# Layer 0 of a CIN tower: 19 matmuls a block in place of 21, with shift 19 held three times in one chunk

### Which function is being tuned?

```python
def _cin_layer(X0, Xi, W, b):
    H = W.shape[0]
    F0_, Fi = (X0.shape[1], Xi.shape[1])
    Wr = W.reshape(H, F0_, Fi)
    return jnp.einsum('hjk,bjd,bkd->bhd', Wr, X0, Xi) + b[None, :, None]
...
X0 = embedded_features          # (B, 39, 16)
Ws = [(W0, b0), (W1, b1), (W2, b2)]
Xi = X0
res = []
for W, b in Ws:
    Xi = _cin_layer(X0, Xi, W, b)
    res.append(Xi.sum(axis=2))
...
h = jnp.concatenate([z, dense_ctx], axis=1)
h = jnp.maximum(h @ W_top1 + b_top1, 0.0)
h = jnp.maximum(h @ W_top2 + b_top2, 0.0)
y = h @ W_top3
```

### What was edited?

The 20 shifts now stand in six chunks of 117 or 128 rows and a last one. The input stands on 128 rows (three times and 11 rows more), and chunks 1, 2, 4 and 5 use the 11 rows beyond 117 for pieces of shift 18; chunk 3 takes its shifts in pieces from two places, because some of its rows give way to the rest of shift 18's weights. The last chunk holds shift 19 three times in its 117 rows. On 39 of these rows (64 to 102) VectorE writes the low part of the product over the high part in the same tile, and the weights of the chunk are low, high, high; one matmul then stands for the three. The weights are put in these places by DMAs at the start, 13 for each of the two weight arrays in place of one. A block's shifted rows take 26 DMAs (3, 4, 4, 5, 4, 4 and 2 for the seven chunks) where they took 20, and the copies of the input 3 where they took 2.

```diff
@@ -61,12 +61,45 @@
 Z2_AT = {i: range(13 * i, 13 * i + 13) for i in range(3)}
 
 
-def shifts0(c):
-    return range(3 * c, min(3 * c + 3, SHIFTS))
+REST = CHUNKS0 - 1
+EXTRA = P - ROWS0
+EXTRA_AT = {1: 18, 2: 21, 4: 28, 5: 29}
+LOW_ROWS = slice(64, 64 + NF)
+def loads0(c):
+    if c == REST:
+        return (0, 19, P - 19), (P - 19, 11, ROWS0 - P + 19)
+    pieces = []
+    for i in range(3):
+        s = 3 * c + i
+        if s == 10:
+            pieces += [(i * NF, s, 32), (i * NF + 32, 11, 7)]
+        elif s == 11:
+            pieces += [(i * NF, s, 29), (i * NF + 29, 11, 10)]
+        else:
+            pieces.append((i * NF, s, NF))
+    if c in EXTRA_AT:
+        pieces.append((ROWS0, EXTRA_AT[c], EXTRA))
+    return pieces
 
 
 def rows0(c):
-    return NF * len(shifts0(c))
+    return P if c in EXTRA_AT else ROWS0
+MOVED_WEIGHTS = (
+    (0, 3, 0, 3, 71), (71, 3, 32, REST, 7), (78, 3, 78, 3, 29), (107, 3, 11, REST, 10),
+    (0, REST, NF, REST, NF), (NF, REST, NF, REST, NF), (2 * NF, REST, NF, REST, NF),
+    (ROWS0, 1, 0, REST, EXTRA), (ROWS0, 2, 21, REST, EXTRA),
+    (ROWS0 + 1, 4, 2 * NF + 29, 3, 10), (ROWS0 + 3, 5, NF + 32, 3, 7),
+)
+W0_LOADS = 2 + len(MOVED_WEIGHTS)
 
 
 def terms_before(c, chunks):
...
@@ -222,7 +257,7 @@
 
         def shifted_count(k):
 
-            return 16 * sum(len(shifts0(i % CHUNKS0)) for i in range(k % SLOTS, k + 1, SLOTS))
+            return 16 * sum(len(loads0(i % CHUNKS0)) for i in range(k % SLOTS, k + 1, SLOTS))
 
         def group_of(n, p, c, q):
             return 2 * (STEPS * n + CHUNKS * p + c) + q
...
@@ -243,8 +278,8 @@
                 else:
                     sp.wait_ge(s_x0rows[g % 2], x0_rows_count(g))
                 cols = slice(blk * COLS, (blk + 1) * COLS)
-                for i in range(1, 3):
-                    sp.dma_start(x0[g % 2][i * NF:(i + 1) * NF, cols], x0[g % 2][0:NF, cols]).then_inc(s_x0full[m % 2], 16)
+                for i, n in ((1, NF), (2, NF), (3, EXTRA)):
+                    sp.dma_start(x0[g % 2][i * NF:i * NF + n, cols], x0[g % 2][0:n, cols]).then_inc(s_x0full[m % 2], 16)
 
             def store_rows(g, fields):
                 sp.wait_ge(s_gathered[g % 2], 16 * NF * ((g + 1) // 2))
...
@@ -261,21 +296,28 @@
                 if k == 0:
                     sp.wait_ge(s_x0first, 2)
                 elif c == 0:
-                    sp.wait_ge(s_x0full[m % 2], 32 * ((m + 1) // 2))
+                    sp.wait_ge(s_x0full[m % 2], 48 * ((m + 1) // 2))
                 if k >= SLOTS:
                     sp.wait_ge(s_prods, k - SLOTS + 1)
-                for i, s in enumerate(shifts0(c)):
-                    sp.dma_start(x0_shifted[i * NF:(i + 1) * NF, k % SLOTS, :],
-                                 x0[g % 2][s:s + NF, blk * COLS:(blk + 1) * COLS]).then_inc(s_shifted[k % SLOTS], 16)
+                for r, s, n in loads0(c):
+                    sp.dma_start(x0_shifted[r:r + n, k % SLOTS, :],
+                                 x0[g % 2][s:s + n, blk * COLS:(blk + 1) * COLS]).then_inc(s_shifted[k % SLOTS], 16)
+
+            def load_w0(raw, name):
+                for c in (slice(0, 3), slice(4, REST)):
+                    sp.dma_start(raw[0:ROWS0, c, :], t[name][:, c, :]).then_inc(s_w0, 16)
+                for row, c, row0, c0, n in MOVED_WEIGHTS:
+                    sp.dma_start(raw[row:row + n, c, :], t[name][row0:row0 + n, c0, :]).then_inc(s_w0, 16)
 
             sp.dma_start(ids[:, 0, :], t["ids"][0:GROUP, :]).then_inc(s_ids0, 16)
-            sp.dma_start(w0_raw, t["w0"]).then_inc(s_w0, 16)
-            sp.dma_start(w0_mirror, t["w0_mirror"]).then_inc(s_w0, 16)
             sp.dma_start(ident[:], t["ident"]).then_inc(s_const, 16)
             sp.dma_start(own[:], t["own_row"]).then_inc(s_const, 16)
             sp.dma_start(bias0[:], t["b0"]).then_inc(s_const, 16)
             sp.dma_start(bias1[:], t["b1"].to_broadcast([P, H])).then_inc(s_const, 16)
             sp.dma_start(bias2[:], t["b2"]).then_inc(s_const, 16)
+            sp.wait_ge(s_w0zero, 2)
+            load_w0(w0_raw, "w0")
+            load_w0(w0_mirror, "w0_mirror")
             sp.dma_start(w1_raw[:, 0:NF, :], t["w1"]).then_inc(s_w1, 16)
             sp.dma_start(ids[:, 1:GROUPS, :],
                          t["ids"][GROUP:B, :].rearrange("(g p) f -> p g f", p=P)).then_inc(s_ids, 16)
...
@@ -444,15 +486,14 @@
 
             def repeat_rows(part, fields):
                 act.wait_ge(s_first[part], 16 * (fields.stop - fields.start))
-                act.activation(rows.rearrange("p (i f) d -> p i f d", f=NF)[:, :, fields, :],
+                act.activation(rows[:, 0:ROWS0, :].rearrange("p (i f) d -> p i f d", f=NF)[:, :, fields, :],
                                gathered[0][0:BLOCK, fields, :].unsqueeze(1).to_broadcast(
                                    [BLOCK, 3, fields.stop - fields.start, D]), ACT.Copy).then_inc(s_rows, 1)
 
             def load_shifted(k):
                 act.wait_ge(s_x0first, 2)
-                for i, s in enumerate(shifts0(k)):
-                    act.dma_start(x0_shifted[i * NF:(i + 1) * NF, k, :],
-                                  x0[0][s:s + NF, 0:COLS]).then_inc(s_shifted[k], 16)
+                for r, s, n in loads0(k):
+                    act.dma_start(x0_shifted[r:r + n, k, :], x0[0][s:s + n, 0:COLS]).then_inc(s_shifted[k], 16)
 
             def high(m, c):
                 k = CHUNKS0 * m + c
...
@@ -612,8 +654,9 @@
                 k = CHUNKS0 * m + c
                 dve.wait_ge(s_high, k + 1)
                 dve.wait_ge(s_prods, k + 1)
-                r = rows0(c)
-                dve.tensor_tensor(prods_lo[k % 2][0:r, :], prods[k % 2][0:r, :], prods_hi[k % 2][0:r, :].bitcast(F32),
+                r = LOW_ROWS if c == REST else slice(0, rows0(c))
+                out = prods_hi if c == REST else prods_lo
+                dve.tensor_tensor(out[k % 2][r, :], prods[k % 2][r, :], prods_hi[k % 2][r, :].bitcast(F32),
                                   ALU.subtract).then_inc(s_low, 1)
 
             def split_x1(m):
...
@@ -646,17 +689,21 @@
                             scalar=x0_t[n % 2][:, 2 * p + q, j:j + 1], in1=bias1[:] if begin else total,
                             op0=ALU.mult, op1=ALU.add).then_inc(s_acc, 1)
 
+            dve.memset(w0_raw[96:P, :, :], 0.0).then_inc(s_w0zero, 1)
+            dve.memset(w0_mirror[96:P, :, :], 0.0).then_inc(s_w0zero, 1)
             dve.memset(dense[:], 0.0).then_inc(s_zeroed, 1)
             dve.memset(wt1_dense[:], 0.0).then_inc(s_zeroed, 1)
             for i in range(2):
                 dve.memset(x0_t[i][:, :, NF:NP2], 1.0).then_inc(s_zeroed, 1)
             dve.wait_ge(s_const, 16 * 5)
             dve.tensor_tensor(own_part[:], own[:, 0:PART], own[:, PART:TILE], ALU.add).then_inc(s_own, 1)
-            dve.wait_ge(s_w0, 32)
+            dve.wait_ge(s_w0, 2 * 16 * W0_LOADS)
             dve.tensor_tensor(w0_raw, w0_raw, w0_mirror, ALU.add).then_inc(s_w0sum, 1)
             dve.wait_ge(s_w0sum, 1)
             dve.wait_ge(s_w0hi, 1)
             dve.tensor_tensor(w0_lo[:], w0_raw, w0_hi[:].bitcast(F32), ALU.subtract).then_inc(s_w0lo, 1)
+            dve.wait_ge(s_w0lo, 1)
+            dve.tensor_copy(w0_hi[0:NF, REST, :], w0_lo[0:NF, REST, :].bitcast(F32)).then_inc(s_w0rest, 1)
             dve.wait_ge(s_w1hi, 1)
             for i, fields in enumerate(FIELDS):
                 dve.wait_ge(s_w1ps, i + 1)
...
@@ -706,7 +753,7 @@
             def turn_first(i):
                 for k in range(D // 2):
                     d = i * D // 2 + k
-                    ins = pe.transpose(parts[i][0:ROWS0, k * BLOCK:(k + 1) * BLOCK], rows[:, :, d],
+                    ins = pe.transpose(parts[i][:, k * BLOCK:(k + 1) * BLOCK], rows[:, :, d],
                                        ident[0:BLOCK, 0:BLOCK])
                 ins.then_inc(s_firstturned, 1)
 
...
@@ -729,11 +776,12 @@
                     pe.wait_ge(s_z0, m)
                 r = rows0(c)
                 pe.wait_ge(s_high, k + 1)
-                pe.matmul(ps_x1[:], w0_hi[0:r, c, :], prods_hi[k % 2][0:r, :], start=(c == 0), stop=False)
-                pe.matmul(ps_x1[:], w0_lo[0:r, c, :], prods_hi[k % 2][0:r, :], start=False, stop=False)
+                if c != REST:
+                    pe.matmul(ps_x1[:], w0_hi[0:r, c, :], prods_hi[k % 2][0:r, :], start=(c == 0), stop=False)
+                    pe.matmul(ps_x1[:], w0_lo[0:r, c, :], prods_hi[k % 2][0:r, :], start=False, stop=False)
                 pe.wait_ge(s_low, k + 1)
-                pe.matmul(ps_x1[:], w0_hi[0:r, c, :], prods_lo[k % 2][0:r, :], start=False,
-                          stop=(c == CHUNKS0 - 1)).then_inc(s_l0, 1)
+                pe.matmul(ps_x1[:], w0_hi[0:r, c, :], (prods_hi if c == REST else prods_lo)[k % 2][0:r, :],
+                          start=False, stop=(c == REST)).then_inc(s_l0, 1)
 
             def layer1(n, p, c):
                 w = len(FIELDS[c]) * H
...
```

(30 more changed lines are left out.)

### What does the profiler show before the change?

One profiled execution on the slowest core, in us unless ns is written; L12 is line 12 of the kernel. 1 busy time (PEld: TensorE's weight loads), 2 busy tenths in 40 slices (PEclk: granted clock), 3 DMA queues, 4 the chain that ended last, 5 costly groups with the idle time before them and its releaser, 6 DMA issues.

```text
span 1327.6 us, 22844 instructions
## 1 busy us (share of the span) xinstructions
PE 1265.9 (95%) x6318; PEld 1031.6 (78%) x6318; DVE 1003.4 (76%) x2962; ACT 939.0 (71%) x3078; POOL 954.8 (72%) x988
## 2 busy tenths in 40 slices
PE   2599999999999999999999999999999999999997
PEld 1477777887888888888888888888888888888776
DVE  2089789868896789958896698967898689867870
ACT  3167778668886778867886678857887578866781
POOL 7788789857896788857897678867889245544562
PEclk9699999999999999999999999999999999999998
DMA  6245656655665466645666466645556546653441
GB/s 235 39 105 113 118 129 142 129 100 116 132 130 108 92 133 136 136 90 108 143 130 126 87 132 134 130 91 109 124 125 133 111 97 140 129 116 77 92 92 28
DMA packets 107707, 153.95 MB, mean 116 GB/s; under 512 B 57672, under 2 KB 63056, under 8 KB 107324
## 3 DMA queue, kind: packets, MB, share of 16 engines
q0 software_dynamic: 28416, 86.47, 35.3%
q1 hardware_dynamic: 78852, 65.55, 18.6%
q10 hardware_dynamic: 312, 0.48, 0.1%
HBM read 10.22 MB, written 0.00 MB: 8 GB/s over the span
## 4 chain that ended last, share of the span: by engine, by line
PE 82%; POOL 7%; ACT 4%; SPq 4%; issue 2%; DMA 1%; DVE 0%; POOLq 0%; DVEq 0%
PE part L752 20%; PE part L756 19%; PE part L753 19%; POOL gathered L327 6%; PE ps_top L775 5%; PE ps_x L732 3%; PE ps_misc L766 3%; PE ps_x L735 3%; PE ps_x L733 3%; ACT terms L500 2%; SPq L255 2%; PE ps_top L787 2%; ACT pair_sums L482 1%; SPq L268 1%; PE ps_top L796 1%
## 5 line engine op out<-in xcount | busy, mean ns | idle before, releaser
L500 ACT ACTIVATE terms<-part,x_t 128x128 f32<-128x128 f32 x2560 | 702.0, 407 | 273.2 <-PE part L756 270.0
L644 DVE SCALAR_TENSOR_TENSOR terms<-part,x_t,terms 128x128 f32<-128x128 f32 x2304 | 643.1, 343 | 140.9 <-PE part L756 131.1
L752 PE MATMUL part<-w_hi,x_hi 128*128 128x512 f32 (+1 forms) x1280 | 510.6, 399 | 5.6 <-DVE terms L644 5.1
L756 PE MATMUL part<-w_hi,x_lo 128*128 128x512 f32 (+1 forms) x1280 | 498.3, 389 | 0.0
L753 PE MATMUL part<-w_lo,x_hi 128*128 128x512 f32 (+1 forms) x1280 | 497.7, 389 | 0.0
L327 POOL DMA_INDIRECT gathered<-in_tbl,ids x312 | 355.9, 1141 | 72.1 <-issue 58.1
L752 PEld LDWEIGHTS part<-w_hi,x_hi 128*128 128x128 f32 x1280 | 241.1, 188 | 68.5 <-DVE terms L644 18.4
L756 PEld LDWEIGHTS part<-w_hi,x_lo 128*128 128x128 f32 x1280 | 240.8, 188 | 51.3 <-DVE x_lo L621 0.3
L753 PEld LDWEIGHTS part<-w_lo,x_hi 128*128 128x128 f32 x1280 | 241.6, 189 | 46.5
L348 POOL TENSOR_TENSOR terms<-terms 128x640 f32<-128x640 f32 x128 | 200.5, 1578 | 42.2 <-DVE prods L608 32.1
L608 DVE TENSOR_TENSOR prods<-x_shifted,x 117x512 f32<-117x512 f32 (+1 forms) x224 | 162.3, 725 | 16.6 <-DMA x_shifted<-x 16.2
(11 more groups left out here) (58 smaller groups left out, 871.5 us busy)
## 6 DMA issues: line engine op xcount, KB each, us to landing
terms<-terms POOLq DMA_DIRECT2D x128, 640.0 KB
x_shifted<-x SPq DMA_DIRECT2D x634, 78.0 KB
gathered<-in_tbl,ids POOLq DMA_INDIRECT x312, 2.3
x<-x SPq DMA_DIRECT2D x62, 78.0 KB
x<-gathered SPq DMA_DIRECT2D x273, 8.0 KB
pair_sums<-in_w SPq DMA_DIRECT2D x1, 2496.0 KB, 10.0
w<-in_w SPq DMA_DIRECT2D x1, 2496.0 KB
wt<-in_wt SPq DMA_DIRECT2D x1, 768.0 KB
```

What stands on the lines that cost most here:

```text
L500: ins = act.activation(terms[p][q][:, unit(i), :], part[:, k * H:(k + 1) * H], ACT.Copy, scale=x0_t[n % 2][:, 2 * p + q, j:j + 1])
L644: dve.scalar_tensor_tensor(out=total, in0=parts[group_of(n, p, c, q) % PARTS][:, k * H:(k + 1) * H], scalar=x0_t[n % 2][:, 2 * p + q, j:j ...
L752: pe.matmul(out, hi, w1_hi[:, f, :], start=True, stop=False)
L756: pe.matmul(out, lo, w1_hi[:, f, :], start=False, stop=True).then_inc(s_part, 1)
```

### What were the times without the change?

| | |
|---|---|
| time, median of 3 runs | 1328.62 us (1328.47 to 1329.74) |
| profiled execution, its own time | 1329.43 us |
| its span | 1327.6 us |
| mean granted TensorE clock | 0.985 of full speed |
| busy: TensorE, VectorE, ScalarE, GpSimd | 95%, 76%, 71%, 72% of the span |
| last of the first group's gathers landed | about 53 us |
| first and last layer-1 matmul start | 77.85 us and 1291.07 us, so 37.9 us a block and 152 us for four |

### Faster or slower?

New time over old: 1.127, so slower.

| | before | after |
|---|---|---|
| time, median | 1328.86 us (1328.47 to 1329.74) | 1497.17 us (1489.3 to 1506.9) |
| ratio to before | | 1.127 (1.120 to 1.134) |
| span of the profiled execution | 1327.6 us | 1492.6 us |
| TensorE busy, matmuls | 1265.9 us, 6318 | 1286.8 us, 6254 |
| mean granted TensorE clock | 0.985 | 0.938 |

The account below looks back on a forecast made before the run. The prediction took TensorE to bound the kernel where the change acts, busy 159.53 of 160 us. Its terms summed as 1328.6 - 14.4 + 3.3 = 1317.5 us, range 1313 to 1324.

Parts of the forecast that it names:

- Its rival: Strongest way to slower: store-block issues take nearer 1 us, slots run dry by about 4 us per group, 1341 us; slower 0.07.
- the price of an issue: SyncE's queue in the main loop: 0.785 us each, 155 issues per four blocks, some 122 of about 152 us; keeps up.
- the lead of five slots: In the block that also stores rows, 64 issues take 50 us against 38; the five slots ahead must cover this.
- Two matmuls less a block: Main loop on TensorE: 62 matmuls fewer over 31 blocks at 0.232 us each take 14.4 us off.
- The wider chunks: The 128-row chunks cost TensorE, VectorE and ScalarE nothing more, since they have the same columns.
- the last chunk's wait for its low part: Before the last chunk's only matmul: no wait expected, as VectorE's low part stands two steps ahead in program order.
- the 3.3 us for the start: Added time: ScalarE's nine loads instead of six lose 2 to 3.5 us, block 1's loads up to 1 us more.

### Why was the prediction wrong?

**The main cause.** One of the new loads, 109 rows of 2 KB for the last chunk, lands late: the chunk is complete 11.5 to 18.5 us after the load's issue, with a median of 15.2 us over the 32 blocks. Cut to 108 rows and 1 row, with one issue more, the changed kernel took 1365.4 us instead of 1497.2; with the number of issues of before (20 a block) it took 1317.5 us with a load of 108 rows and 1423.4 us with one of 109. So this single row is worth 106 to 132 us of a loss of 168. In the trace its rows go out as a train of packets 0.080 us apart, as from a single DMA engine, which makes 8.7 us if nothing else is in the way. 109 is a prime. The Trainium skill states the rule on the page "DMA: Bandwidth & Descriptors", section "Why a DMA increments its semaphore by 16 and not by 1": a DMA runs on the largest number of engines, up to 16, that divides the slowest dimension of both its access patterns. By that rule 108 rows use 12 engines and 109 use one. The trace agrees in the landing records of the weight loads at the start: before, two loads of 117 rows left 28 records, 14 each (13 engines and one record more), and after, 26 loads of 117, 71, 39, 29, 11, 10 and 7 rows left 272, which is what that rule gives with 71 and 29 rows on one engine each.

**Why five slots didn't cover it.** The load of the last chunk may be issued when the product of chunk 1 has freed its slot (one of the five buffers for shifted rows), in step 1 of the block, and the product that needs it stands in step 11. Ten steps, each with six matmuls of layer 1 and half a chunk of layer 0, are (60 + 15) x 0.232 = 17.4 us at TensorE's pace; in the trace it is 17.2 us in most blocks and 27 us in one of four. That is barely as long as a landing of 15 to 18 us, and only if SyncE issues at once. From 278 us until the last three blocks, where it did issue at once, VectorE waited 0.3 to 0.9 us. In the block whose loads share the queue with the 39 stores, the issue came 12 to 14 us after the slot was free and VectorE waited 12.5 to 13.7 us; in the block after it these were 7.5 to 9.1 us and 2.8 to 8.1 us. A late issue alone did no harm: with 108 rows and 20 issues a block, the load was issued 4.6 to 8.9 us late behind the stores, its chunk was complete 2.4 to 3.9 us later, and VectorE didn't wait. Where VectorE stands, it frees no PSUM bank, and TensorE stops. What lies behind the load is late as well: the 8-row load after it took 2.1 us to issue as a median and up to 8.8 (0.67 as a median with 108 rows), and a copy of the input behind it landed after 12.4 us.

**The step that failed first: the loads were counted, not looked at.** The prediction priced every new load as one issue of SyncE and let the data land in no time worth naming, as the 39-row loads of before had. Its rival, a queue that falls behind in the blocks that store rows until slots run dry, named the place where most of the waiting stands, but had the issues alone as the cause: it put 4 us for each of six groups of four blocks and gave 1341 us, where the changed kernel's VectorE waited 16 to 24 us in each of these groups.

**The second step that failed: the price of an issue.** It took 0.785 us from 15 issues in a row at the start, made 122 us of 152 for a group of four blocks, and let the lead of five slots cover the block with the stores. Over the loop of the kernel before, an issue took 0.94 us on average (865 us for 921), because a quarter of them took over 1 us; with 155 issues that is 146 us, and the queue has little slack. The second loss comes with the added issues: with the 109-row load cut, 27 issues a block cost 1365.4 - 1317.5 = 47.9 us over 20, and a 28th cost 14.9 us more. VectorE's waits for rows that are left there after 282 us, 46.7 us, stand in the very blocks that the rival named, some 8 us for each of six groups where it had 4. In the kernel before, with its 21 matmuls, 26 issues a block for shifted rows and 3 for copies cost only 15.6 us, all of it before 282 us. Why nearly the same count costs the faster kernel three times as much isn't settled; its pieces also have other shapes, and the runs don't separate that.

**What was right.** Two matmuls less a block do shorten the time: with nothing but those left out, the kernel before took 1318.1 us, 11.4 us less, where 14.4 were forecast; TensorE's busy time fell by 12.7 us. The wider chunks and the last chunk's wait for its low part cost nothing: with 108 rows and 20 issues the whole new arithmetic took 1317.5 us (a run for the time alone: some of its rows hold other fields than the layer needs). That this is also the forecast is luck: of the forecast's terms the 14.4 us came out at 11.4, and the 3.3 us for the start at none that can be seen. ScalarE's nine loads took 1.2 us more than its six had, not 2 to 3.5, and they began 1.4 us earlier, so its first work stood at 64.33 us, before at 64.50. But the first layer-1 matmul came 7.9 us later, at 85.7 us, because of the first 109-row load: with 108 rows and 1 row it came at 77.7 us.

**How the loss is made up.** The new arithmetic with 20 issues a block and no 109-row load gained 11.6 us, the added issues cost 47.9 us, and the 109-row load 131.8 us: 168.1 of the 168.3 us. Against the kernel with 108 rows and 20 issues, which does the same 6254 matmuls, TensorE was idle for 205.8 us instead of 62.4 and busy for 1286.8 instead of 1253.9: 143 us of waiting and 33 us in which the same matmuls ran slower, at a mean granted clock of 0.938 instead of 0.987.

### What carries over to other kernels?

A DMA has a width as well as a size: before rows are cut or merged, look at the factors of each row count, and move a row from one piece to another rather than leave a large piece with a prime number of rows. Price a queue by the mean of its issues over the stage where it has to keep up, not by the median or by the first ones; when a bottleneck engine is made faster, the queue that feeds it is the next to look at. A deep prefetch covers only what is between the moment that its slot comes free and the moment that it is read, which here was 17 us of a block of 38, and less by as much as the queue was behind: look at the block in which the queue is fullest, not at the average.

### What did the runs show of the hardware?

- One row more can change a landing: the chunk with 109 rows of 2 KB in one load was complete 15.2 us after the issue (median), with 108 rows and 1 row after 2.7 us, and that cut made the kernel 131.8 us faster. For a small piece the same cut brought nothing: with 29 rows cut to 28 and 1, and so one issue more, the kernel was 14.9 us slower.
- The 109-row load holds back the queue that issued it: the issue behind it took 2.1 us as a median and up to 8.8 us (0.67 us as a median behind 108 rows), and a copy of the input issued after it landed only after 12.4 us.
- A long stop of TensorE is paid twice. After 8.6 us without a matmul, which ended at 263.5 us, the granted clock was 0.50 until 267 us, the lower of the clock's two levels (1.2 and 2.4 GHz), and matmuls stood 0.43 us apart where they stand 0.23 us apart in the loop:

```profile
243.26 17.68 DMA x_shifted<-x
...
261.58 1.91 DVE terms L687 x7
263.48 0.04 issue
263.53 0.80 PE part L800
264.32 0.43 PE part L801
264.75 0.43 PE part L804
```
